# Two-layer conditioned FFN with routed experts: a bound on the index of the row scatters, in place of spare rows in DRAM

### What does this kernel compute?

```python
def _experts_all(x, g, gb, w1, b1, w2, b2):
    y = gelu(einsum('bsd,edf->bsef', x, g) + gb)
    y = y * (einsum('bsd,edf->bsef', x, w1) + b1)
    return einsum('bsef,efd->bsed', y, w2) + b2

def _L1_ffn_ref(...):                  # E, SH, K = 16, 2, 2; D, F = 256, 128
    aff = sigmoid(einsum('bsd,de->bse', x, wa))
    topk_p, topk_i = top_k(aff, K)
    topk_p = topk_p / sum(topk_p)
    combine = sum(one_hot(topk_i, E) * topk_p[..., None], axis=2)
    routed = einsum('bsed,bse->bsd', _experts_all(x, rg, ...), combine)
    shared = sum(_experts_all(x, sg, ...), axis=2)
    return x + shared + routed

x = x + _L0_ffn_ref(_L0_cond_ref(x, ...), ...)
x = x + _L1_ffn_ref(_L1_cond_ref(x, ...), ...)
```

### What was edited?

The index of a row without a token is still made as before. The scatter now has a bound of 2,047 on the index, and a row whose index is above it is skipped without an error. The 31 x 128 spare rows of `token_out` are gone.

```diff
-        token_out = nc.dram_tensor("token_out", [NT * P * TOPK + NS * P, D], f32).ap()
+        token_out = nc.dram_tensor("token_out", [NT * P * TOPK, D], f32).ap()
...
                 nc.gpsimd.indirect_dma_start(token_out, bass.IndirectOffsetOnAxis(ap=dest[:, t:t + 1], axis=0),
-                                             rr[:, s, :], None).then_inc(d_rr[s], 16)
+                                             rr[:, s, :], None, bounds_check=NT * P * TOPK - 1, oob_is_err=False).then_inc(d_rr[s], 16)
```

### What did one profiled run look like?

How to read it: one execution, slowest core, us unless ns; L and a number is a source line. 1 busy time by engine, 2 the same in 40 slices (tenths; PEclk the granted TensorE clock), 3 DMA queues, 4 the chain that set the end, 5 groups by cost and what they waited for, 6 DMA issues and landing times.

```text
span 176.2 us, 2821 instructions
## 1 busy us (share of the span) xinstructions
PE 126.2 (72%) x630; PEld 89.6 (51%) x631; DVE 130.2 (74%) x368; ACT 78.5 (45%) x183; POOL 98.2 (56%) x136
## 2 busy tenths in 40 slices
PE   0017049475459897998999599999999999998000
PEld 0014035122258786874443488777677788776000
DVE  1216347999997976987797489999999979844590
ACT  0058238999897457123111364343334445400320
POOL 1377065698693100277774007888888856570460
PEclk9999656999755999996999999999999999999855
DMA  1936902999034672999831543444434554224971
GB/s 49 356 124 216 333 8 70 323 197 386 14 113 126 224 252 91 293 397 428 342 127 62 153 107 96 155 125 140 160 120 121 182 167 133 77 105 153 296 249 45
DMA packets 17710, 31.36 MB, mean 178 GB/s; under 512 B 2752, under 2 KB 12224, under 8 KB 17440
## 3 DMA queue, kind: packets, MB, share of 16 engines
q1 hardware_dynamic: 13728, 23.57, 41.9%
q0 software_dynamic: 2768, 6.45, 10.2%
q10 hardware_dynamic: 1200, 1.18, 2.1%
HBM read 21.84 MB, written 9.34 MB: 177 GB/s over the span
## 4 chain that ended last, share of the span: by engine, by line
DVE 23%; issue 18%; PE 15%; POOL 14%; DMA 14%; ACT 10%; SPq 2%; DVEq 2%; POOLq 0%
PE S L784 6%; POOL token_out L379 6%; PE M L784 5%; POOL slot_in L372 4%; ACT arena L441 4%; DMA cond<-table,rowidx 4%; PE T L792 4%; DVE owner L724 3%; DVE x_sb L746 3%; DMA arena<-token_out 3%; DVE gub L732 3%; POOL cond L306 3%; DMA idx_sb<-idx 3%; DVE yr L739 2%; DMA slot_in<-y_sb,slot 1%
## 5 line engine op out<-in xcount | busy, mean ns | idle before, releaser
L379 POOL DMA_INDIRECT token_out<-x_sb,dest x31 | 30.3, 977 | 21.8 <-DVE dest L726 14.3
L784 PE MATMUL M<-arena,xrT 128*128 x124 | 33.4, 391 | 0.0
L372 POOL DMA_INDIRECT slot_in<-y_sb,slot x16 | 15.6, 976 | 20.4 <-DVE slot L624 15.8
L784 PEld LDWEIGHTS M<-arena,xrT 128*128 128x128 f32 x124 | 21.1, 190 | 3.8 <-issue 1.8
L784 PE MATMUL S<-x_sb,blk 128*128 128x256 f32 x32 | 12.5, 511 | 12.7 <-DVE blk L535 12.6
L482 ACT ACTIVATE gl<-gub 128x128 f32<-128x128 f32 x31 | 9.6, 310 | 24.0 <-DVE gub L732 24.0
L784 PE MATMUL S<-arena,yrT 128*128 x62 | 19.7, 400 | 0.0
L784 PE MATMUL M<-yT_sb,wsh 128*128 128x512 f32 x32 | 15.9, 655 | 0.0
L746 DVE TENSOR_TENSOR x_sb<-S,bdown_sb 128x256 f32<-128x256 f32 x31 | 12.8, 414 | 2.3 <-PE S L784 1.4
L732 DVE TENSOR_TENSOR gub<-M,raw 128x256 f32<-128x256 f32 x31 | 12.9, 416 | 2.1 <-PE M L784 1.4
L792 PE MATMUL T<-ident_f,arena 128*128 128x128 f32 x64 | 11.5, 334 | 4.0 <-ACT arena L448 3.9
(11 more groups left out here) (140 smaller groups left out, 279.2 us busy)
## 6 DMA issues: line engine op xcount, KB each, us to landing
arena<-wrouted SPq DMA_DIRECT2D x16, 384.0 KB, 3.6
xr<-slot_in SPq DMA_DIRECT2D x31, 129.0 KB, 2.2
bdown_sb<-bdown SPq DMA_DIRECT2D x1, 2304.0 KB, 13.2
slot_in<-empty SPq DMA_DIRECT2D x1, 2064.0 KB, 11.5
raw<-brouted SPq DMA_DIRECT2D x1, 2048.0 KB, 15.6
arena<-token_out SPq DMA_DIRECT2D x8, 256.0 KB, 4.9
x_sb<-x ACTq DMA_DIRECT2D x2, 512.0 KB, 8.7
raw<-w1t SPq DMA_DIRECT2D x1, 1024.0 KB, 9.4
```

The source lines that it names most:

```text
L372: nc.gpsimd.indirect_dma_start(slot_in, bass.IndirectOffsetOnAxis(ap=slot[:, g, k:k + 1], axis=0), y_sb[:, g, :], None).then_inc(d_scatter ...
L379: nc.gpsimd.indirect_dma_start(token_out, bass.IndirectOffsetOnAxis(ap=dest[:, t:t + 1], axis=0), rr[:, s, :], None).then_inc(d_rr[s], 16)
L784: return nc.tensor.matmul(o, l, r, start=start, stop=stop)
```

### How fast was the old version?

| | |
|---|---|
| time, median of 3 runs | 179.06 us (179.02 to 180.65) |
| span of the profiled execution | 176.2 us |
| PE busy | 126.2 us (72%) |
| DVE busy | 130.2 us (74%) |
| ACT busy | 78.5 us (45%) |
| POOL (GpSimd) busy | 98.2 us (56%) |
| DMA | 31.36 MB, mean 178 GB/s |
| software queue q0 | 2,768 packets, 6.45 MB, 10.2% |
| DMA share, 110 to 120, 120 to 130, 130 to 140 us | 0.48, 0.42, 0.45 |
| DMA share, 140 to 150, 150 to 160 us | 0.50, 0.26 |

### What happened to the run time?

The edit cost 2.1% of the run time.

With the bound the kernel takes 183.33 us (median of 4 runs, 182.56 to 185.55), against 179.86 us for the kernel before beside it (179.02 to 181.22): a ratio of 1.021, 95% interval 1.0153 to 1.0266. It is slower; whether by more or less than 2% the interval leaves open. The ratio compares fast runs alone, and the profiled execution after (185.55 us) was a slow one, so the ratio is not that of the two medians, 1.019.

A forecast was written before the change was run, and what follows sets the result against it. GpSimd was taken to bound the first 17 sends; 179.06 us less 0.8 for the last landing plus 0.1 lost over the sends gave 178.4 us, range 174.8 to 181.8.

The forecast's parts named there:

- GpSimd bounds the first 17 sends, VectorE cannot run ahead: Routed stage, until 137 us: GpSimd sets the pace, a send every 1.92 us; VectorE's dest write ends with GpSimd's addition.
- The last landing gets 0.5 to 1 us shorter, as the last tiles probably hold no real row: End of the routed stage: the last send's landing, 2.40 us and on the path, loses an estimated 0.5 to 1 us.
- Fewer writes buy little else: Routed stage: 2.0 MB fewer writes gain little beyond the last landing, as DMA engines are only 0.26 to 0.50 busy.
- the prediction's sum: Whole kernel: 179.06 us, less 0.8 for the last landing, plus 0.1 lost over the sends, gives 178.4 us.
- The sends' instruction decides; it is taken as unchanged, 0.1 us lost in all: GpSimd's sends, about 23 on the path: the bound's effect on their instruction decides; taken as unchanged, about 0.1 us lost.
- a register set for the bound: GpSimd's sends: setting a register might lengthen the instruction; 0.1 us on each of about 23 sends would be 2.3 us.
- The strongest way to the other side: 0.15 us on each of 23 sends, 181.8 us: Routed stage: the bound lengthens sends, 3.5 us in all; with the landing's gain about 181.8 us; slower by over 1%: 0.27.

### Why the prediction missed, and where the time went

The kernel became about 2% slower (183.33 against 179.86 us, a ratio of 1.021). The main cause is where a wait stands. The bound is given to the scatter in a register, so the program gained 31 register moves on GpSimd's sequencer, one ahead of each send, and the wait for GpSimd's own addition `sum_rows`, which the send had carried, now stands on the move. The sequencer is held until the addition has ended, and only then passes the send on: idle time of GpSimd between that addition and the send went from 0.28 to 0.78 us. With 8 such sends among the first 16 that is 8 x 0.50 = 4.0 us, and 16 x 0.02 = 0.3 us for the sends' own length; measured were 4.5 us (31.17 to 35.70 us). Of these, 1.3 us came back behind the additions, where the sends catch up at 1.29 us each (20.31 to 18.99 us), and 0.3 us at the last landing: about 2.9 us net, against 3.5 us between the medians. What the other 0.6 us are, one execution of each kernel does not show.

Three runs show it. With the register written once ahead of the loop, bound and skipping kept, the kernel took 0.996 of the time before (0.9923 to 0.9996). With no bound and no move, and only the wait for the addition put into an instruction of its own ahead of the send, it took 1.0202 of it (1.0121 to 1.0282), with the same 0.78 us. With bound, skipping and all 31 moves kept, and only the wait for `sum_rows` taken from ahead of the send to the addition that needs its result, it took 0.9998 of it (0.9956 to 1.0039), with 0.17 us.

The trace alone does not show what the sequencer does in the 0.53 us that the chain calls issue. The Trainium skill, page "Perfetto Trace Analysis", describes the parts: under "DMA Instruction — SWDGE (GPSIMD)" such a DMA is pushed into a wait queue, where it waits for its semaphores while the sequencer goes on, and under "Sequencer-only Instruction (DRAIN, etc)" the sequencer does the waiting, and is free for the next instruction only behind it. The traces agree: with the wait on the send it starts 0.28 us behind the addition, with the wait on the sequencer 0.78 us, whether a move or a plain wait holds it.

Point by point:

- *GpSimd bounds the first 17 sends, VectorE cannot run ahead.* The first half is right, and the reason why 0.5 us of idle time there shows in full: two tiles went from 3.90 to 4.46 us, and with the wait moved to the addition that needs it, 0.11 us less idle time, to 3.82 us (30.58 / 8). The second held only before, where each of these sends but the first started 1.2 to 1.3 us behind its rows, and the profile's chain ran along VectorE, busy 9.7 to 9.8 of every 10 us. With GpSimd slower VectorE did run ahead, until the ring was full: the rows of the send at 131.35 us were ready 5.9 us earlier. What held it shows in the writes of `dest`, 0.64 to 0.66 us each beside GpSimd's additions before: after the change one that fell into GpSimd's idle time took 0.16 us (at 130.64 us), and one beside an addition 0.66 us (132.48 to 133.14, where the addition ended at 133.11). The Trainium skill, page "SBUF — State Buffer", section "SBUF: two separate sides", calls the port pair that VectorE and GpSimd share an exclusive lock, held for a whole instruction, which an instruction of VectorE with two inputs in SBUF needs against one of GpSimd that reads SBUF. The trace agrees with 0.16 and 0.66 us.
- *The last landing gets 0.5 to 1 us shorter, as the last tiles probably hold no real row.* Right in direction, too large: 2.40 to 2.09 us. The last send wrote nothing (96 packets and 0.00 MB, against 0.26 MB before), and still needed 2.09 us. Each number is from one execution: 2.08 us in two more bounded and skipping kernels, 2.40 us in both without a bound, and 3.29 us with the bound and no skipping.
- *Fewer writes buy little else.* Right: 1.96 MB less on the software queue (6.45 to 4.49 MB), and no gain that the runs resolve; with the bound and all rows written the ratio was 1.022, with rows skipped 1.021. With rows skipped and the register written once it was 0.996 (0.9923 to 0.9996), the gain that the prediction's sum had (178.4 of 179.06 us), but with rows skipped and the wait moved 0.9998 (0.9956 to 1.0039). So a gain of some tenths of a microsecond is neither shown nor ruled out.
- *The sends' instruction decides; it is taken as unchanged, 0.1 us lost in all.* This is the step that failed. The prediction named "a register set for the bound" only as something that might lengthen the send and priced it by the send's duration. That duration did stay almost the same (977 to 994 ns, and 993 to 998 ns in the three other bounded kernels, 977 ns in the other unbounded one). The price was in the idle time ahead of it, 0.50 us at every second send, because a new instruction came between a wait and the instruction that had carried it.
- *The strongest way to the other side: 0.15 us on each of 23 sends, 181.8 us.* Near in what it lets the sends lose, 3.5 us, and wrong in its mechanism: 0.5 us of idle time ahead of 8 sends, about 0.02 us in the length of each, and 1.3 us given back later.

The 5.3 us in which VectorE waits for landings after the change look like the cause, but the runs speak for a follow-up: with the bound gone and only the wait held by the sequencer they are 3.6 us, and with all moves kept and the wait moved away the trace lists none. And the rows of the eighth to the sixteenth send after the change were ready 5 to 6 us ahead of it.

### What carries over to other kernels?

When a change gives an instruction an operand in a register, count the register moves that the program gains, and look at which instruction now carries the wait: a wait on the engine's instruction lets the sequencer hand it over early, a wait on a move or on a plain wait instruction ahead of it does not, and here that was 0.50 us each time. Write a constant register once ahead of the loop, or put an engine's wait for its own result in front of the instruction that needs it, not behind the one that made it; either brought the time back to that of the kernel before, and neither showed a clear gain over it. Idle time that changes while durations stay the same is the place to look, and the releaser that the profile names for it can be one that had long been done.

### What was not expected of the hardware?

- A send behind an addition on GpSimd starts 0.28 us behind it when the send carries the wait, and 0.78 us behind it when the sequencer waits first; of these, 0.53 to 0.54 us lie between the sequencer's instruction and its next one. Where the send waits for no addition, a register move of 29 ns adds nothing: 0.17 us of idle time with all 31 moves in place.
- A bounded scatter of 128 rows has the same length on GpSimd (mostly 980 to 1,010 ns, 16 to 21 ns over the unbounded one's mean) whether its rows are written or skipped: means of 993 ns with nothing skipped, and 994, 995 and 998 ns with half of the rows skipped. Rows that are skipped save bytes, not GpSimd's time; the queue shows 2,768 packets in both cases. A send of which every row is skipped still takes 2.08 to 2.09 us to land, against 2.40 us for a full one without a bound.
